# A decoder layer on eight cores: the order of the self-attention, fillers, and where the keys are rounded

## The diff under test

Twenty more filler matmuls run between the transposes of the first layernorm and the first queries. Queries are loaded ahead of keys, and the context ahead of the output weights and biases. Logits of group 0 come ahead of the second half of the queries, then all other logits in a row, then the diagonal (now in bank ps_s[0], behind eight exponents), then both halves of the values. The context is rounded behind group 1's maxima, not group 2's; its remainder on GpSimd comes ahead of the biases. TensorE puts x into the bank in which the output projection accumulates, so VectorE takes the moments straight from it and copies x1 afterwards. The keys are rounded behind head 0's exponent bias. The two operations of each bias are tensor_scalar with two scalars where they were scalar_tensor_tensor.

```diff
--- before.py
+++ after.py
@@ -200,6 +200,7 @@
             return CUTS[c + 1] - CUTS[c]
 
         WARM = 26
+        FIRST_WARM = 20
         FIRST_ORDER = (2, 0, 1, 3)
         TAIL_WARM = 22
         TG = -(-KT // 4)
@@ -230,15 +231,15 @@
             load(mask_got, mask_in[:, :], mask)
             for k in range(2):
                 cols = slice(k * BANK, (k + 1) * BANK)
+                load(pq_got[k], w_pq[:, cols], pq[:, cols])
                 load(pk_got[k], w_pk[:, cols], pk[:, cols])
-                load(pq_got[k], w_pq[:, cols], pq[:, cols])
             load(pv_got, w_pv[:, :], pv)
             load(wq_got, w_wq[:, :], wq)
+            load(ctx_got, ctx_raw[:, 0:SK], ctx_t)
             load(po_got, w_po[:, :, :], po.rearrange("(c p) d -> p c d", p=P))
             load(bias_got, bq_c[:, :], bq_t)
             load(bias_got, bk_c[:, :], bk_t)
             load(bias_got, bv_c[:, :], bv_t)
-            load(ctx_got, ctx_raw[:, 0:SK], ctx_t)
             load(wk_got, w_wk[:, :, :], wk_t)
             load(wo_got, w_wo[:, :, :], wo.rearrange("(c p) d -> p c d", p=P))
             load(wv_got, w_wv[:, :, :], wv_t)
@@ -298,6 +299,10 @@
                 pool.tensor_tensor(qk_prod[:, half, :], qs[:, half, :], ks[:, half, 0:P], ALU.mult).then_inc(prod_done, 1)
                 pool.wait_ge(prod_done, k + 1)
 
+            pool.wait_ge(ctxhi_done, 1)
+            pool.tensor_tensor(ctx_lo[:, :], ctx_raw[:, :], ctx_hi[:, :].bitcast(F32),
+                               ALU.subtract).then_inc(ctx_split, 1)
+            pool.wait_ge(ctx_split, 1)
             pool.wait_ge(bias_got, 48)
             for a in range(2):
                 rows = slice(a * DK, (a + 1) * DK)
@@ -306,10 +311,6 @@
             pool.tensor_copy(bk_heads[DK:P, :, 1], bk_c[DK:P, :]).then_inc(bk_done, 1)
             pool.wait_ge(bk_done, 1)
 
-            pool.wait_ge(ctxhi_done, 1)
-            pool.tensor_tensor(ctx_lo[:, :], ctx_raw[:, :], ctx_hi[:, :].bitcast(F32),
-                               ALU.subtract).then_inc(ctx_split, 1)
-            pool.wait_ge(ctx_split, 1)
             inverse_root(2)
 
             then(pool.memset(ones[:, :], 1.0))
@@ -399,7 +400,7 @@
             def logits(g):
 
                 pe.wait_ge(qs_done, g // 2 + 1)
-                pe.wait_ge(ks_done, (2, 2, 4, 4)[g])
+                pe.wait_ge(ks_done, (1, 2, 4, 4)[g])
                 if g == 3:
                     pe.wait_ge(es_done, 4)
                 for a in range(2):
@@ -414,11 +415,11 @@
 
             def diagonal(k):
 
-                pe.wait_ge(qs_done, 2)
+                pe.wait_ge(es_done, 8)
                 pe.wait_ge(ones_done, 1)
                 pe.wait_ge(prod_done, k + 1)
                 for p in range(k * NP // 2, (k + 1) * NP // 2):
-                    mm = pe.matmul(ps_t[1][:, 2 * p:2 * p + 2], qk_prod[:, p, :], head_ones[:, :], start=True,
+                    mm = pe.matmul(ps_s[:, 0, 2 * p:2 * p + 2], qk_prod[:, p, :], head_ones[:, :], start=True,
                                    stop=True)
                 mm.then_inc(diag_mm, 1)
 
@@ -427,35 +428,38 @@
                 pe.matmul(ps_t[n][:, :], xt0[:, 0:P], w_pv[:, n * BANK:(n + 1) * BANK], start=True,
                           stop=True).then_inc(vs_mm, 1)
 
+            for _k in range(FIRST_WARM):
+                pe.matmul(ps_t[1][:, 0:P], ident_b[:, :], ident_b[:, :], start=True, stop=True)
             pe.wait_ge(xt0_dve, 1)
             self_q(0)
             pe.wait_ge(xt0_act, 1)
             self_k(0)
             self_k(1)
-            self_q(1)
             pe.wait_ge(mask_done, 1)
             logits(0)
+            self_q(1)
             self_k(2)
             self_k(3)
             logits(1)
+            logits(2)
+            logits(3)
+            diagonal(0)
+            diagonal(1)
             pe.wait_ge(pv_got, 16)
             values(0)
-            logits(2)
-            diagonal(0)
-            logits(3)
-            diagonal(1)
+            values(1)
 
             pe.wait_ge(es_done, 12)
             pe.wait_ge(wq_got, 16)
-            pe.transpose(ps_s[:, 3, 0:P], w_wq[:, 0:P], ident[:, :]).then_inc(wqt_mm, 1)
-            pe.wait_ge(gap_done, 1)
-            values(1)
-
-
+            pe.transpose(ps_s[:, 2, 2 * P:3 * P], w_wq[:, 0:P], ident[:, :]).then_inc(wqt_mm, 1)
+
+            pe.matmul(ps_s[:, 3, 0:P], ident[:, :], x_in[:, 0, :], start=True, stop=False)
             pe.wait_ge(po_got, 16)
 
             def turn_self(g):
                 pe.wait_ge(os_done, g + 1)
+                if g == 2:
+                    pe.wait_ge(wqt_cp, 1)
                 for c in range(2 * g, 2 * g + 2):
                     mm = pe.transpose(turned_bank(g)[:, (c % 2) * P:(c % 2 + 1) * P],
                                       o_self[:, c * P:(c + 1) * P], ident[:, :])
@@ -467,7 +471,7 @@
                 else:
                     pe.wait_ge(ot_cp_dve, 1)
                 for c in range(2 * g, 2 * g + 2):
-                    mm = pe.matmul(ps_s[:, 3, 0:P], o_self_t[:, c, :], w_po[:, c, :], start=(c == 0),
+                    mm = pe.matmul(ps_s[:, 3, 0:P], o_self_t[:, c, :], w_po[:, c, :], start=False,
                                    stop=(c == NP - 1))
                 return mm
 
@@ -591,6 +595,7 @@
             for a in range(2):
 
                 pe.matmul(qf_bank(a)[:, 0:P], w_qk[:, a, :], xt1[:, :], start=True, stop=True).then_inc(qf_mm, 1)
+            pe.wait_ge(x1_done, 1)
             cross_q(0, 4, ps_s[:, CH - 1, :])
             pe.wait_ge(ctx_split, 1)
             for c in FIRST_ORDER:
@@ -883,7 +888,7 @@
                 if g == 0:
                     copy_k(2)
                     copy_k(3)
-                if g == 2:
+                if g == 1:
                     dve.wait_ge(ctx_got, 16)
                     dve.wait_ge(pad_done, 1)
                     dve.tensor_copy(ctx_hi[:, :], ctx_raw[:, :]).then_inc(ctxhi_done, 1)
@@ -914,11 +919,11 @@
             dve.wait_ge(diag_mm, 2)
             dve.wait_ge(nmax_done, 2 * GROUPS)
             dve.tensor_tensor(gap[:, :].rearrange("p (g a j) -> p g a j", a=2, j=2),
-                              ps_t[1][:, 0:H].rearrange("p (g j a) -> p g a j", a=2, j=2),
+                              ps_s[:, 0, 0:H].rearrange("p (g j a) -> p g a j", a=2, j=2),
                               nmx[:, :].rearrange("p (g a j) -> p g a j", a=2, j=2), ALU.add).then_inc(gap_done, 1)
             inverted = invert_sums(first_twelve)
             dve.wait_ge(wqt_mm, 1)
-            dve.tensor_copy(wq_turned[:, :], ps_s[:, 3, 0:P]).then_inc(wqt_cp, 1)
+            dve.tensor_copy(wq_turned[:, :], ps_s[:, 2, 2 * P:3 * P]).then_inc(wqt_cp, 1)
             weighed = weights(first_twelve, inverted)
             weigh_values(0, weighed)
             weigh_values(1, weighed)
@@ -932,9 +937,12 @@
             dve.tensor_copy(o_self_t[:, 2 * g:2 * g + 2, :],
                             turned_bank(g)[:, 0:2 * P].rearrange("p (c n) -> p c n", n=P)).then_inc(ot_cp_dve, 1)
             dve.wait_ge(ys_mm, 1)
-            dve.tensor_tensor(x1[:, :], ps_s[:, 3, 0:P], x_in[:, 0, :], ALU.add).then_inc(x1_done, 1)
+            moments([ps_s[:, 3, 0:P]])
+            dve.tensor_copy(x1[:, :], ps_s[:, 3, 0:P]).then_inc(x1_done, 1)
             dve.wait_ge(x1_done, 1)
-            normalise(2, [x1[:, :]], [xn1[:, :]], xn_done)
+            dve.wait_ge(rstd_done, 3)
+            dve.tensor_scalar(xn1[:, :], x1[:, :], mv[:, 0, 0:1], rstd[:, 0:1], ALU.subtract,
+                              ALU.mult).then_inc(xn_done, 1)
 
 
             def start_sums():
@@ -950,10 +958,6 @@
             dve.wait_ge(xt_mm, 1)
             dve.tensor_copy(xt1[:, :], ps_t[0][:, 0:P]).then_inc(xt_cp, 1)
 
-
-            dve.wait_ge(keys_got, 32)
-            for rows, tiles in ((P, slice(0, FT)), (KL, slice(FT, KT))):
-                dve.tensor_copy(keys_hi[0:rows, tiles, :], keys_raw[0:rows, tiles, :]).then_inc(keyshi_done, 1)
 
             def query_rest(part):
                 src, hi, lo = qf_part(part)
@@ -991,10 +995,10 @@
                     copy_share(0, 0, 4, ps_t[0][:, :])
                     dve.wait_ge(t_done, 1)
                 dve.wait_ge(dve_step, three)
-                then(dve.scalar_tensor_tensor(out=nb[:, u:u + 1], in0=mx[:, u, CH - 1:CH], scalar=mx3[:, u:u + 1],
-                                              in1=t_bk[:, u:u + 1], op0=ALU.max, op1=ALU.add))
-                dve.scalar_tensor_tensor(out=ebias[:, u:u + 1], in0=nb[:, u:u + 1], scalar=-TEMP,
-                                         in1=t_bk8[:, u:u + 1], op0=ALU.mult, op1=ALU.add).then_inc(ebias_done, 1)
+                then(dve.tensor_scalar(nb[:, u:u + 1], mx[:, u, CH - 1:CH], mx3[:, u:u + 1], t_bk[:, u:u + 1],
+                                       ALU.max, ALU.add))
+                dve.tensor_scalar(ebias[:, u:u + 1], nb[:, u:u + 1], -TEMP, t_bk8[:, u:u + 1], ALU.mult,
+                                  ALU.add).then_inc(ebias_done, 1)
 
```

(4 more changed lines are left out.)

## What the kernel has to compute

```python
# x (4, 256, 128), ctx_1024 (4, 1601, 128), 16 heads of 64
def _L0_attn_ref(x, P_q, P_k, P_v, P_o):
    Q = jnp.einsum('bmd,hdk->bhmk', x, P_q)
    K = jnp.einsum('bmd,hdk->bhmk', x, P_k)
    V = jnp.einsum('bmd,hdv->bhmv', x, P_v)
    logits = jnp.einsum('bhmk,bhnk->bhmn', Q, K) * math.sqrt(D_K)
    logits = jnp.where(causal[None, None], logits, -jnp.inf)
    key_weights = jax.nn.softmax(logits, axis=-1)
    o = jnp.einsum('bhmm,bhmv->bhmv', key_weights, V)      # only the diagonal
    y = jnp.einsum('bhmv,hdv->bmd', o, P_o)
    return y
def _L0_xattn_ref(query, key, value, ...):
    q, k, v = query @ Wq + bq, key @ Wk + bk, value @ Wv + bv   # split in heads
    attn = softmax(einsum('bqhd,bkhd->bhqk', q, k) / TEMP)
    out = einsum('bhqk,bkhd->bqhd', attn, v).reshape(...) @ Wo + bo + query
    return layernorm(out) * ln_gamma + ln_beta
x = x + _L0_attn_ref(_layernorm(x), P_q, P_k, P_v, P_o)
x = x + _L0_xattn_ref(_layernorm(x), ctx_1024, ctx_1024, ...)
x = x + _L0_ffn_ref(_layernorm(x), w_gate, w_up, w_down)   # silu(gate) * up, 384 wide
```

## Where the time went without the edit

| what | before |
|---|---|
| median of 3 runs (lowest to highest) | 166.32 us (165.95 to 167.47) |
| profiled execution: time, span of the slowest core | 165.81 us, 164.3 us |
| busy: PE, PEld, DVE, ACT, POOL | 150.0, 130.9, 108.1, 91.8, 23.8 us |
| spans of cores 0 to 7 | 160.9, 162.4, 157.4, 164.3, 161.0, 162.9, 158.8, 164.3 us |
| mean granted clock of cores 0 to 7 | 0.968, 0.978, 0.989, 0.969, 0.978, 0.958, 0.989, 0.958 |
| chain that ended last, by engine | PE 80%; DVE 6%; issue 4%; DMA 4%; ACT 2% |

### One profiled run, no edit

One profiled execution on the slowest core, in us unless ns is written; L12 is line 12 of the kernel. 1 busy time (PEld: TensorE's weight loads), 2 busy tenths in 40 slices (PEclk: granted clock), 3 DMA queues, 4 the chain that ended last, 5 costly groups with the idle time before them and its releaser, 6 DMA issues.

```text
span 164.3 us, 3573 instructions; the slowest of 8 cores (157.4 to 164.3 us)
## 1 busy us (share of the span) xinstructions
PE 150.0 (91%) x1035; PEld 130.9 (80%) x1035; DVE 108.1 (66%) x280; ACT 91.8 (56%) x263; POOL 23.8 (15%) x36
## 2 busy tenths in 40 slices
PE   3589996885999899999999999999999999999874
PEld 3377653674998688899999998999999999999443
DVE  0303668558539577788787778887787787845532
ACT  0511477235065749658758759759758758754001
POOL 2403228048980000000000000000000000000110
PEclk9999999999569689999999999999999999999999
DMA  2989997400000000000000000000000000000000
GB/s 74 155 329 245 279 259 204 142 2 0 4 0 0 0 0 4 2 0 2 4 0 0 4 2 0 4 0 0 2 4 2 0 4 0 0 4 0 2 0 16
DMA packets 7136, 7.18 MB, mean 44 GB/s; under 512 B 781, under 2 KB 5966, under 8 KB 7118
## 3 DMA queue, kind: packets, MB, share of 16 engines
q1 hardware_dynamic: 7118, 6.96, 15.5%
HBM read 6.89 MB, written 0.07 MB: 42 GB/s over the span
## 4 chain that ended last, share of the span: by engine, by line
PE 80%; DVE 6%; issue 4%; DMA 4%; ACT 2%; POOL 1%; SPq 1%; DVEq 0%; ACTq 0%; POOLq 0%
PE ps_zy L554 19%; PE ps_t L544 14%; PE ps_s L531 8%; PE ps_s L535 8%; PE ps_s L532 7%; DMA w_pq<-in_pq 4%; PE ps_s L395 3%; PE ps_s L554 3%; PE ps_zy L511 2%; PE ps_zy L580 2%; PE ps_t L387 2%; PE ps_zy L410 1%; PE ps_s L410 1%; PE ps_t L502 1%; PE ps_s L470 1%
## 5 line engine op out<-in xcount | busy, mean ns | idle before, releaser
L784 ACT ACTIVATE pt_hi<-ps_t 128x512 fp32r<-128x512 f32 x64 | 33.1, 517 | 28.4 <-PE ps_t L544 27.6
L977 DVE TENSOR_REDUCE mx<-ps_s 128x1 f32<-128x288 f32 (+1 forms) x64 | 35.5, 572 | 15.7 <-PE ps_s L535 15.7
L1005 DVE TENSOR_TENSOR pt_lo<-ps_t,pt_hi 128x512 fp32r<-128x512 f32 x64 | 36.3, 584 | 3.5 <-ACT pt_hi L784 3.5
L773 ACT ACTIVATE probs<-ps_s,ebias 128x512 f32<-128x512 f32 (+1 forms) x64 | 37.7, 593 | 0.3 <-DVE ebias L996 0.2
L544 PE MATMUL ps_t<-ident,probs 128*128 128x128 f32 (+1 forms) x208 | 34.0, 277 | 0.5 <-ACT probs L773 0.4
L544 PEld LDWEIGHTS ps_t<-ident,probs 128*128 128x128 f32 (+1 forms) x208 | 25.5, 143 | 3.8 <-issue 1.3
L531 PE MATMUL ps_s<-ctx_hi,qf_hi 128*128 128x288 f32 (+1 forms) x64 | 26.4, 413 | 0.2 <-ACT probs L773 0.2
L554 PE MATMUL ps_zy<-pt_hi,keys_hi 128*128 128x256 f32 (+1 forms) x91 | 26.3, 289 | 0.0
L554 PE MATMUL ps_zy<-pt_lo,keys_hi 128*128 128x256 f32 (+1 forms) x91 | 26.0, 285 | 0.0
L554 PE MATMUL ps_zy<-pt_hi,keys_lo 128*128 128x256 f32 (+1 forms) x91 | 25.4, 280 | 0.0
L535 PE MATMUL ps_s<-ctx_hi,qf_lo 128*128 128x288 f32 (+1 forms) x64 | 23.0, 360 | 1.9 <-DVE qf_lo L962 1.9
(11 more groups left out here) (170 smaller groups left out, 206.1 us busy)
## 6 DMA issues: line engine op xcount, KB each, us to landing
ctx_raw<-in_ctx_t SPq DMA_DIRECT2D x1, 800.5 KB, 7.7
keys_raw<-in_ctx_k SPq DMA_DIRECT2D x1, 768.0 KB
w_pk<-in_pk SPq DMA_DIRECT2D x2, 256.0 KB, 5.8
w_pq<-in_pq SPq DMA_DIRECT2D x2, 256.0 KB, 7.1
w_pv<-in_pv SPq DMA_DIRECT2D x1, 512.0 KB, 8.9
w_wq<-in_wq SPq DMA_DIRECT2D x1, 512.0 KB, 9.8
w_po<-in_po SPq DMA_DIRECT2D x1, 512.0 KB, 10.8
w_wk<-in_wk_t SPq DMA_DIRECT2D x1, 512.0 KB, 8.5
```

The lines of the kernel that those rows point to most:

```text
L773: act.activation(probs[:, u % 2, CUTS[c]:CUTS[c + 1]], ps_s[:, c, 0:w], ACT.Exp, bias=ebias[:, u:u + 1], scale=TEMP, accum_out=sums[:, u, ...
L784: act.activation(hi, src, ACT.Copy).then_inc(pthi_done, 1)
L977: return dve.tensor_reduce(mx[:, u, c:c + 1], ps_s[:, c, 0:chunk_width(c)], AX.X, ALU.max)
L1005: dve.tensor_tensor(lo, src, hi.bitcast(F32), ALU.subtract).then_inc(ptlo_done, 1)
```

## Measured

The edit saved 4.5% of the run time.

The changed kernel takes 160.19 us (median; the kernel before 166.41 us beside it), a ratio of 0.9554 with a 95% interval of 0.9453 to 0.9656. The profiled execution took 158.49 us, with a span of 157.0 us on the slowest core, core 1. The ratio is taken over the executions of 158.49 and 159.78 us; those of 160.59 and 175.25 us, in which the cores of one die showed a lower granted clock than the others, are left out of it, while the median has all four.

A forecast was written before the change was run, and what follows sets the result against it. TensorE was taken to bound the kernel, busy 91% of the span with 80% of the chain of waits. Terms 1.9 + 1.4 + 0.5 + 0.6 + 0.4 = 4.8 us gave 161.5 us, between 157.8 and 164.8.

The forecast's parts named there:

- The right move: Rounding of the keys moved behind head 0's exponent bias: 1.9 us for the wait plus 1.4 us for the clock.
- the 0.5 us for the fillers: Ahead of the first queries: twenty fillers cost 0.7 us, may return up to 1.7; 0.5 us gain counted in all.
- The wait, put at 1.9 us: At TensorE's first product with qf_lo: it stands 1.87 us behind the keys' rounding; moving that saves 1.9 us.
- The clock behind the wait, put at half of 2.8 us: From 42.75 to 48.38 us: without the gap about 2.8 us less at full clock; half counted, 1.4 us.
- the next wait of TensorE: After the gap in head 0's scores: TensorE's next waits may take clock or time back, so only half of 2.8 counted.
- the step that named the wrong cause: VectorE's rounding of the keys, from 36.03 us: its 3.58 us were taken as the cost of the work.
- adverse case: Keys' rounding takes 3.6 us again behind the bias, fillers cost 0.7, only 1.9 and 0.4 gained: 168.3 us.
- 0.6 us for an earlier w_diag: Self-attention start: earlier logits and GpSimd subtraction free w_diag (1.23 us long), which then waits for transposed wq; 0.6 us left.
- x added by TensorE, put at 0.4 us: On the chain to the moments: VectorE's 0.29 us sum and its hand-over leave it, 0.4 us less.

## Review

### Why the prediction was right, and which of its terms were mis-sized

The prediction said 161.5 us, between 157.8 and 164.8; the kernel took 160.19 us, 6.2 us less than before where the sum had 4.8. The right move was named as the largest, but it was put at 3.3 us and is worth 5.7; the 3.58 us that the rounding took before were put down to the wrong cause, and of the 0.5 us for the fillers nothing was seen.

**The main cause** is that the rounding of the keys on VectorE, which GpSimd's work at the same time stretched from 1.08 to 3.58 us, no longer stands ahead of head 0's first remainder (qf_lo), for which TensorE waited; with the wait the fall of the clock behind it is gone. Done alone in the kernel before, this move took the time from 165.62 to 159.90 us, a ratio of 0.965 (0.957 to 0.973), against 0.955 (0.945 to 0.966) for the whole change, and gave 4.4 of the 6.4 us of mean span. With the rounding alone put back to its old place in the changed kernel, the ratio was only 0.989 (0.979 to 0.999).

**The wait, put at 1.9 us: right.** From the first product with qf_hi to the first with qf_lo it was 2.37 us before and 0.35 us after on every core, 2.0 us less.

**The clock behind the wait, put at half of 2.8 us: too small.** The prediction feared that the next wait of TensorE would take the clock again. It did not: after the change no core had a half clock between the first scores and its last microsecond, where before five of eight had one that began within 1.6 us of the wait's end, four of them for 6.8 us and one for 3.4. Core 3 before, busy time by stretch (us, then PE, PEld, DVE, ACT, POOL busy, PEclk, DMA share, GB/s); its wait ended at 40.02:

```profile
37.00:39.00 2.00, 1.15 (x10) 0.92 (x9) 2.00 (x2) 1.46 (x6) 1.86 (x2) 1.00 0.00 0
39.00:41.00 2.00, 0.98 (x5) 0.88 (x6) 1.59 (x4) 0.95 (x3) 1.71 (x3) 1.00 0.00 0
41.00:43.00 2.00, 2.00 (x10) 1.82 (x9) 1.53 (x3) 0.00 (x0) 1.79 (x2) 0.59 0.03 8
```

Against cores at full clock this core lost 1.3 us up to the first exponent and 0.9 up to head 0's first transpose: 2.2 us, where the prediction had 2.8 and counted 1.4. Filling the wait with 32 small matmuls, in the changed kernel with the rounding put back, took the time from 164.01 to 160.88 us with the wait as long as ever; so about 3 us of the slowest core's time are clock alone. Another half clock, behind head 0's first transpose, cost 1.4 us on four of eight cores before. It came on 4 of 16 cores in the two kernels that put the keys back, with and without fillers in the wait, and on 1 of 40 in the five profiled kernels without that wait. That it hangs on the wait is what these counts suggest; how is open. The Trainium skill, "TensorE: Matmul & The Clock Gate", section "What's actually happening", says that the clock is set by how busy TensorE has been of late. The stretches agree: with the rounding put back, 1.15 and 1.00 us busy of 2.00 ahead of the fall to 0.50 (core 1), and no fall there when the same stretches read 1.94 and 2.00, with the fillers in the wait. The last section has a fall behind stretches that read 2.00 of 2.00.

**Why the rounding took 3.58 us: the step that named the wrong cause.** The prediction took this for the cost of the work and let its adverse case rest on it (3.6 us again behind the bias). The work is 1.08 us. The rest was waiting for GpSimd, which was multiplying and adding up the value bias at that time: in the changed kernel with the rounding back in its old place and that work of GpSimd moved behind it, the rounding took 1.08 us and the ratio was 0.957 (0.948 to 0.965), as good as that of the whole change. The adverse case did not come about, for GpSimd is idle at the new place: its next operation, the remainder of the keys, waits for the rounding (41.90 behind 40.81 on core 1 after).

**A term that was missing: the first exponent bias, 0.7 us.** In the kernel before, on the three cores at full clock in the stage from the first product with qf_hi to head 0's first exponent, one operation of a single element per partition took 1.18 to 1.20 us, where its other fifteen take 0.22. It is a scalar_tensor_tensor with two operands in SBUF, and it ended as GpSimd's subtraction of the keys did (core 1, before):

```profile
43.77 1.20 DVE L994 SCALAR_TENSOR_TENSOR nb<-mx,t_bk 128x1 f32<-128x1 f32 x1 [0.17 <-DVE t_bk L973]
...
41.51 3.44 POOL L330 TENSOR_TENSOR keys_lo<-keys_raw,keys_hi 128x1536 fp32r<-128x1536 f32 x1 [0.20 <-POOL bv_wo L321]
```

With the rounding put back in the changed kernel the same step is a tensor_scalar with two operands of one value per partition as its scalars. It ran in the middle of the same GpSimd operation and took 0.27 us (core 0):

```profile
40.71 0.27 DVE L1002 TENSOR_SCALAR nb<-mx,t_bk 128x1 f32<-128x1 f32 x1 [0.18 <-DVE t_bk L981]
...
38.42 3.45 POOL L331 TENSOR_TENSOR keys_lo<-keys_raw,keys_hi 128x1536 fp32r<-128x1536 f32 x1 [0.20 <-POOL bv_wo L322]
```

On full-clock cores this stage took 7.38 us before and 6.66 with the rounding put back, 0.7 us less. The traces put this down to the form of this operation; no run changed the form alone. On core 3, the slowest before, the operation came only when the subtraction had ended and took 0.22 us: what a full clock would have gained there, this hold would in part have taken. The new forms cost a little elsewhere: 0.27 and 0.21 us each instead of 0.22 and 0.16, and at full clock the part behind head 0's first transpose takes 114.1 us and more with them, 113.9 to 114.0 with the old forms. With the keys moved and the old forms kept, the first such operation took 0.22 us too, as GpSimd is idle at this point; so the new form then brings nothing there.

**Start and order, put at 0.5 for the fillers and 0.6 us for an earlier w_diag: the sum near, the fillers' part not shown.** Up to the first transpose of the self-attention's output the mean fell by 1.17 us, of which some 0.5 are what the same start varies by from kernel to kernel. From the first query on, that stretch took at best 18.1 us in the old order and 17.5 in the new one, so 0.6 us is what order, loads and w_diag give together; w_diag, which had waited for GpSimd's subtraction of the context (1.23 us), took 0.17 and then stood behind the transposed wq, as predicted. The fillers made no difference in the time: moving the keys gave a ratio of 0.9650, moving them and adding the fillers 0.9659. Without them the changed kernel took 159.90 us, a quotient of 0.961 against 0.963 with them. They start the queries later on most cores and shorten them on some (1.11 instead of 2.05 us); in the old order part of that was lost again to a half clock near 27 us, on five of eight cores.

**x added by TensorE, put at 0.4 us: right.** From the first transpose of the self-attention's output to the first folded queries the full-clock cores took 6.82 us before and 6.43 after; no run changed this alone. The mean fell by 0.73, because on two cores the clock had been half there before.

### What to carry to other kernels

A VectorE operation that takes several times what its size asks should be held against GpSimd's timeline: if it ends with a GpSimd operation, its place alone may not be the fault, and moving either of the two may give the time back (here 2.5 us of 3.58, by either move). A wait of TensorE costs more than its length where the granted clock falls after it: here a wait of 2 us cost the slowest core another 3, and small matmuls into a free bank gave those back without shortening the wait. Where the spans of equal cores differ by several microseconds, cut every core's timeline at the same program points: the smallest value of each stage is the stage at full clock, and what lies above it is mostly the clock (at the start also the loads: the first queries began between 7.24 and 10.11 us before). The smallest value isn't the work alone, as a wait that all cores share stays hidden in it: here 7.38 us still held 2.0 us of wait.

### What the runs showed of the hardware

- Idle time isn't all that comes before a fall of the granted clock. In the changed kernel, core 1 was busy throughout from 19 to 27 us, and the clock still fell at about 23.5 us, behind the sixteen records of the diagonal, with two columns each. The two products of the values then took 3.62 us by their records, where they took 1.96 on core 0 at full clock. Core 1, after:

```profile
21.00:23.00 2.00, 2.00 (x21) 1.63 (x17) 2.00 (x4) 1.84 (x9) 2.00 (x1) 1.00 0.98 304
23.00:25.00 2.00, 2.00 (x8) 1.10 (x8) 0.48 (x3) 2.00 (x10) 1.67 (x3) 0.65 0.85 244
25.00:27.00 2.00, 2.00 (x4) 0.73 (x3) 0.00 (x0) 0.32 (x2) 0.55 (x3) 0.50 0.66 123
```

  It cost core 1 about 1.7 us and made it the slowest. In the five profiled kernels with the new order of logits, diagonal and values the clock fell to half between 22 and 25 us on 12 of 40 cores. Whether the diagonal brings it about wasn't tried.
- An operation of one or a few elements per partition on VectorE can be held up for a microsecond: 1.20 instead of 0.22 us for nb (one element), 1.23 instead of 0.17 us for w_diag (twelve), both with two inputs in SBUF and both ending as GpSimd's subtraction of a large tile did.
